# Attention accumulators: the rescaling of strand 2 moves from GpSimd to VectorE

## The edit

VectorE now rescales strands 0 and 2, GpSimd strands 1 and 3. The semaphore counts that VectorE and ScalarE wait for follow; the lists are read by both engines' loops shown above, and nothing else is different.

```diff
-                VECTOR_SCALES = (0,)
+                VECTOR_SCALES = (0, 2)
                 POOL_SCALES = [c for c in range(STRANDS) if c not in VECTOR_SCALES]
...
                         if done.exists:
                             if done.c in VECTOR_SCALES:
-                                dve.wait_ge(vector_scaled, done.w + 1)
+                                dve.wait_ge(vector_scaled, done.w * len(VECTOR_SCALES) + VECTOR_SCALES.index(done.c) + 1)
...
                             need(act, scaled, (U.w - 2) * len(POOL_SCALES))
-                            need(act, vector_scaled, U.w - 2)
+                            need(act, vector_scaled, (U.w - 2) * len(VECTOR_SCALES))
```

## What the kernel has to compute

```python
N, E = (2500, 82500)
H, D = (32, 8)
def _hgt_layer(x, Wk, Wq, Wv, Wa, Watt, Wmsg, pri, skip, src, dst, etype):
    ...
    k_e, q_e, v_e = (k[src], q[dst], v[src])
    ...
    a = (kw * q_e).sum(-1) * pri[:, etype].T / np.float32(np.sqrt(D))
    amax = jax.ops.segment_max(a, dst, num_segments=n)
    ea = jnp.exp(a - amax[dst])
    att = ea / jax.ops.segment_sum(ea, dst, num_segments=n)[dst]
    h = jax.ops.segment_sum(m * att[:, :, None], dst, num_segments=n).reshape(n, H * D)
    h = h @ Wa
    ...
```

## The kernel as it stood

| | |
|---|---|
| time, median of 3 runs | 4588.68 us (4584.68 to 4591.88) |
| time of the profiled execution | 4583.55 us |
| its span | 4581.8 us |
| 3700 to 4000 us, in the second attention stage | VectorE busy 267.57 us, GpSimd 253.16 us, TensorE 249.99 us, ScalarE 184.61 us |
| granted TensorE clock there | 1.00 |
| GpSimd rescaling t_AGG with t1a_factors, whole kernel | 258 times, 960 ns each, 247.6 us |

### Its profile

One profiled execution on the slowest core, in us unless ns is written; L12 is line 12 of the kernel. 1 busy time (PEld: TensorE's weight loads), 2 busy tenths in 40 slices (PEclk: granted clock), 3 DMA queues, 4 the chain that ended last, 5 costly groups with the idle time before them and its releaser, 6 DMA issues. The chain is left out here.

```text
span 4581.8 us, 80094 instructions
## 1 busy us (share of the span) xinstructions
PE 3587.0 (78%) x13488; PEld 2271.3 (50%) x13489; DVE 2861.9 (62%) x6307; ACT 1602.4 (35%) x5256; POOL 3215.7 (70%) x3280
## 2 busy tenths in 40 slices
PE   5877777777877877778888888885878888888883
PEld 3444444444443333346566656664556566566662
DVE  4033333333333333349888888887478888888886
ACT  1300000000000000026666666663156666666661
POOL 0077777774777777758888888884068888888881
PEclk9978888888677787779999999998989999999997
DMA  4344444443333333345555555552155555555560
GB/s 148 141 134 132 122 132 123 131 123 104 114 114 118 114 118 114 118 124 173 170 172 170 170 169 171 170 172 77 78 157 170 168 169 170 169 169 171 170 171 28
DMA packets 245247, 644.93 MB, mean 141 GB/s; under 512 B 62392, under 2 KB 102614, under 8 KB 239990
## 3 DMA queue, kind: packets, MB, share of 16 engines
q0 software_dynamic: 176128, 541.37, 40.8%
q1 hardware_dynamic: 60990, 76.21, 5.0%
q10 hardware_dynamic: 7992, 26.02, 1.5%
HBM read 575.94 MB, written 67.44 MB: 140 GB/s over the span
## 5 line engine op out<-in xcount | busy, mean ns | idle before, releaser
L1002 POOL DMA_INDIRECT c_rows<-table,c_index x1368 | 1308.0, 956 | 601.4 <-issue 306.7
L1086 PE MATMUL bank<-c_rows,c_onehot 128*128 128x256 f32 x2736 | 1078.8, 506 | 415.4 <-DMA c_rows<-table,c_index 311.5
L1086 PEld LDWEIGHTS bank<-c_rows,c_onehot 128*128 128x128 f32 x2736 | 543.3, 233 | 949.7 <-DMA c_rows<-table,c_index 438.9
L885 POOL DMA_INDIRECT t1a_rows<-table,t1a_index x688 | 701.7, 1020 | 363.2 <-ACT t1a_index L867 199.4
L1030 DVE TENSOR_TENSOR OWN<-OWN,bank 128x256 f32 x684 | 288.1, 421 | 1032.9 <-PE bank L1086 990.1
L885 POOL DMA_INDIRECT t0a_rows<-table,t0a_index x688 | 697.2, 1013 | 209.9 <-issue 124.0
L1355 PE MATMUL bank<-t0a_weighted,t0a_onehot 128*128 128x288 f32 x1376 | 400.3, 414 | 22.7 <-DVE t0a_weighted L1293 20.9
L1355 PE MATMUL bank<-t1a_weighted,t1a_onehot 128*128 128x288 f32 x1376 | 400.2, 414 | 21.2 <-DVE t1a_weighted L1293 18.7
L1326 PE MATMUL bank<-OWN,t0a_turned_onehot 128*128 x1376 | 376.4, 397 | 30.9 <-issue 23.7
L1326 PE MATMUL bank<-OWN,t1a_turned_onehot 128*128 x1376 | 375.1, 395 | 31.4 <-issue 24.3
L1287 DVE TENSOR_TENSOR t_AGG<-t_AGG,bank 128x288 f32 x688 | 306.3, 445 | 5.7 <-POOL t_AGG L1229 3.5
(11 more groups left out here) (299 smaller groups left out, 5452.2 us busy)
## 6 DMA issues: line engine op xcount, KB each, us to landing
c_rows<-table,c_index POOLq DMA_INDIRECT x1368, 2.8
table<-p_stage ACTq DMA_DIRECT2D x20, 1024.0 KB, 3.9
table<-c_stage SPq DMA_DIRECT2D x20, 1024.0 KB, 4.4
t0a_resets<-step_resets SPq DMA_DIRECT2D x344, 32.1 KB
t1a_resets<-step_resets SPq DMA_DIRECT2D x344, 32.1 KB
t0a_rows<-table,t0a_index POOLq DMA_INDIRECT x688, 3.6
t1a_rows<-table,t1a_index POOLq DMA_INDIRECT x688, 3.6
table<-c_stage SPq DMA_DIRECT2D x20, 512.0 KB, 3.2
```

The source lines that it names most:

```text
L885: nc.gpsimd.indirect_dma_start(out=rows[:, U.slot, u, 0:width], out_offset=None, in_=table, in_offset=bass.IndirectOffsetOnAxis(ap=index_n ...
L1002: nc.gpsimd.indirect_dma_start(out=rows[:, U.slot, u, :], out_offset=None, in_=table, in_offset=bass.IndirectOffsetOnAxis(ap=index_now[:, ...
L1086: last = nc.tensor.matmul(bank[U.r % 2][:, 0:D], onehot[:, U.slot, u, :], rows[:, U.slot, u, :], start=(u == 0), stop=(u == STEPS - 1))
```

## Forecast, written ahead of the run

GpSimd was taken to pace the attention stages, VectorE after the change: 13.15 - 0.50 + 0.2 - 0.2 = 12.65 us a round, plus 0.1 us for new waits. Saving 0.4 us over 172 rounds, about 70 us, gave 4518 us, range 4478 to 4568.

## Measured

The kernel now needs 3.1% less time.

The change makes the kernel faster: 4443.31 us (median of 4, 4438.83 to 4446.1) against 4587.94 us before on the same chip, a ratio of 0.9685 with a 95% interval of [0.9672, 0.9699], or 144.6 us less. The profiled execution took 4438.83 us, with a span of 4437.1 us. The time lies outside the predicted 4478 to 4568 us: the direction was right, the gain twice as large as forecast.

What follows compares the result with a forecast made beforehand.

Steps and rivals of the forecast that it cites:

- The main cause: Attention stages: GpSimd sets the pace, its round of 13.1 us being the whole period; the change takes off one 0.97 us rescale.
- GpSimd's own round: Attention stages: eight gathers, each with a 0.25 us gap, plus rescales; one rescale fewer drops it to about 12.15 us.
- VectorE's slack: VectorE, attention stages: 0.50 us a round spent waiting for gathered rows that a saturated GpSimd asked for late; should go.
- VectorE becomes the limit: Attention stages after the change: GpSimd's round drops to about 12.15 us, so VectorE limits, at 12.65 us a round.
- the added rescale: VectorE, first unit of a round: strand 2's rescale costs 0.46 us plus about 0.2 us idle ahead, 0.66 us.
- wait for gathered rows, and the message multiply's stretching: VectorE, per round: the 0.50 us wait goes and 0.2 us of multiply stretching comes back.
- wait for ScalarE's weights: VectorE, before a round's first messages: the 0.45 us wait is filled by the added rescale.
- new waits between TensorE and VectorE: Attention stages: an allowance of 0.1 us a round for waits the change might bring.
- It fills that wait: VectorE, first unit of a round: strand 2's rescale fills the 0.45 us wait for ScalarE, costing net 0.2 us.
- What stretches the message multiply: VectorE's multiply averages 0.80 us against 0.68 alone, stretched to 1.17 by an overlapping GpSimd rescale; 0.2 us a round back.

## Afterwards

### Why the direction was right and the size wrong

A round is four units of 256 edges: eight gathers and some rescales on GpSimd, four message multiplies on VectorE. The two attention stages have 172 rounds.

**The main cause.** GpSimd paced the attention stages before, and the change takes one of its three rescales a round away. With that rescale left out and given to nobody the kernel was 183.5 us faster (ratio 0.9602), 1.07 us in each of 172 rounds; with the rescale added on VectorE and GpSimd left as it was, it took 4588.07 us against 4599.72 us, no slower. The change does both and gained 144.6 us (ratio 0.9685). The prediction named this cause, and it holds. A stretch of GpSimd's timeline before shows why the step is so direct (start us, us, engine, idle before):

```profile
2706.31 0.99 POOL L885 DMA_INDIRECT t0a_rows<-table,t0a_index  x1 [0.15 <-issue]
2707.60 0.95 POOL L885 DMA_INDIRECT t0a_rows<-table,t0a_index  x1 [0.30 <-issue]
2708.57 1.15 POOL L1229 TENSOR_TENSOR t_AGG<-t_AGG,t0a_factors 128x288 f32 x1
2709.88 0.99 POOL L885 DMA_INDIRECT t0a_rows<-table,t0a_index  x1 [0.16 <-issue]
2711.17 1.12 POOL L885 DMA_INDIRECT t0a_rows<-table,t0a_index  x1 [0.30 <-DVE t_AGG L1287]
```

From 3500 to 4100 us before, every gap is one of these: 0.305 us between gathers, 0.157 us behind a rescale, 0.017 us ahead of it. None is longer, so GpSimd never waited. A rescale that leaves takes its 0.971 us and two short gaps along and puts one gap between gathers in their place: 0.971 + 0.017 + 0.157 - 0.305 = 0.84 us, and the round went from 13.15 to 12.31 us. That the two agree so closely is in part luck, since the instructions that stayed also changed, by amounts that cancel (see GpSimd's own round below). With the change, too, only one gap of 600 us is longer than these, so GpSimd still paced.

**VectorE's slack: right.** The prediction held that VectorE was waiting for a GpSimd that was late, 0.50 us a round for gathered rows. With VectorE's own rescale left out the kernel gained only 0.4%, and the wait for rows grew from 23.2 to 41.5 us in the same 600 us; with the change it is gone.

**The step that failed: "VectorE becomes the limit", at 12.65 us a round.** The prediction let GpSimd's round fall to 12.15 us and took VectorE, with the added rescale, to be slower than that. With the change a round takes 12.31 us, and it is GpSimd that works through it without a pause, while VectorE still idles for 9.1 us in 600 ahead of its rescales. VectorE can do the same work faster: with strands 0 and 1 on VectorE, the same counts, a round took 12.0 us, and with three rescales on VectorE 11.8 us. The terms behind 12.65 us can be set beside the distances from one VectorE start to the next, per round, over 2250 to 2850 us of both traces (GpSimd set the pace in both, so the last column shows what VectorE fitted into GpSimd's round):

| part of a round | predicted | measured |
|---|---|---|
| wait for gathered rows, and the message multiply's stretching (multiply to the next unit's first product) | -0.70 us | 2.95 to 2.18: -0.77 us |
| the added rescale (first product to reduction) | +0.66 us | 3.57 to 3.65: +0.08 us |
| wait for ScalarE's weights (addition to message multiply) | -0.45 us | 1.90 to 1.45: -0.45 us |
| the one-element instruction of line 1278 | none | 0.13 to 0.51: +0.38 us |
| scans | none | 1.53 to 1.48: -0.05 us |
| new waits between TensorE and VectorE | +0.10 us | none seen |
| sum | -0.4 us | -0.81 us |

The largest mis-sized term is the added rescale: +0.66 us in the sum, +0.08 us measured. It was priced at its recorded 0.46 us and an idle time of 0.2 us ahead. VectorE's instructions overlap in the records: the rescale lasts 0.45 us and the next one starts 0.37 us after it. And it falls where the reduction has to wait for the product before it anyhow: product to reduction is 0.71 us without a rescale between them, and 0.60 + 0.37 us with one as a rule. Idle time ahead of VectorE's rescales is met at 25 of 98 of them. The other product-to-reduction distances also shortened, from 0.77 to 0.71 us on average.

**"It fills that wait": true and worth almost nothing.** The prediction let the added rescale fill VectorE's wait for ScalarE's weights, 0.45 us a round, and so cost only 0.2 us net. That wait did vanish, but with the rescale of strand 1 moved in place of strand 2's, which leaves that wait at 18.6 us in 600, the kernel took 4398.22 us (ratio 0.9562), 1.3% less than with the change. In the kernel before, filling the wait alone bought about 0.3%. The wait was slack beside GpSimd.

**GpSimd's own round: 12.15 us predicted, 12.30 us measured.** The prediction gave every gather a gap of 0.25 us. That is a mean of the 0.305 and 0.157 us above, and with fewer rescales more gathers have the longer one: 105.0/391 = 0.269 us, 0.15 us a round more. The rescales got shorter (971 to 923 ns, 0.10 us a round) and the gathers longer (1023 to 1034 ns, 0.09 us), which cancels.

**What stretches the message multiply: misread.** The prediction took its 1.17 us to come from a GpSimd rescale that overlaps it, and expected 0.2 us a round back with one rescale fewer. But that multiply starts at 2708.01 us, inside the gather that ends at 2708.55, and the rescale starts only at 2708.57 (both in the lines above). The multiply ends 0.63 us after the gather. With the change the gathers stayed, and the multiply's mean fell only from 812 to 795 ns over 3500 to 4100 us, 0.07 us a round. The same is seen in the trace with the change, a stretch of the timeline of both engines (start us, us, engine):

```profile
2654.38 0.95 POOL L885 DMA_INDIRECT t0a_rows<-table,t0a_index  x1 [0.30 <-issue]
...
2654.86 1.10 DVE L1293 TENSOR_TENSOR t0a_weighted<-t0a_rows,t0a_weighted 128x512 f32<-128x512 f32 x1
...
2655.35 1.16 POOL L1229 TENSOR_TENSOR t_AGG<-t_AGG,t0a_factors 128x288 f32 x1
...
2655.89 0.67 DVE L1255 TENSOR_TENSOR t0a_rows<-t0a_rows,bank 128x512 f32<-128x512 f32 x1
```

VectorE's multiply starts inside GpSimd's gather, overlaps it by 0.47 us and takes 0.42 us longer than its 0.68 us alone: it ends 0.63 us after the gather (2655.96 and 2655.33). GpSimd's rescale, started at 2655.35, in turn ends at 2656.51, 0.55 us after the multiply: it takes 1.16 us, where 0.70 us is its shortest in this trace. Each looks as if most of its work began when the other ended, and that VectorE's two SBUF inputs matter in this was tested: with one input of the multiply taken from PSUM (ones in place of the softmax weights) the multiply took 677 ns and not 795, the gathers 972 and not 1034, GpSimd's rescales 805 and not 923, and the kernel 0.9462 of the time before. The Trainium skill, page "SBUF — State Buffer", section "Who interferes with whom", says that a VectorE instruction with two SBUF inputs contends with a GpSimd instruction that reads SBUF, and that the order of issue decides which of the two is blocked; these rows agree, the later one being 0.42 and 0.46 us longer than at its shortest. The Trainium skill's page "Perfetto Trace Analysis", section "Optimizing Scalar/DVE Operations", warns that moving work between these two engines might not help. Here it did, by 3.15%, since GpSimd had no slack and VectorE had some.

What stays open is why strand 1 is the better one to move. With strands 0 and 1 on VectorE 3 of 200 message multiplies last longer than 720 ns, against 81 of 195 with the change, and the gathers take 973 ns and not 1034, so the engines hold each other up less. But which meetings that placement avoids follows from how the two sequences fall into step, and no run took that apart.

### What to carry to other kernels

An engine's busy and idle time always add up to the period, so look at the lengths of its gaps: if every gap has the same length as others of its kind, the engine is not waiting, whatever the profile names as what ended the gap. An engine that never waits is the one to relieve: count the gaps that change with the move, and price the work that another takes over by the distance from start to start there, with and without it, not by its recorded duration. A wait on an engine that is not the pacing one is worth nothing by itself: here filling it gained about 0.3%, and the placement that left it open was 1.3% faster. Before GpSimd and VectorE are traded against each other, compare both engines' mean durations with their shortest: what lies between them is, here, at least in part time lost where they meet, and it changes with every move.

### What the runs showed that was not expected

- Where an operand lies can be worth as much as moving an instruction: the message multiply with its second factor (filled with ones) in PSUM and not in SBUF, the same shape and waits, took the kernel from a ratio of 0.9685 to 0.9462, 2.3%.
- GpSimd's indirect gathers take part in the exclusion: they last 0.95 us when undisturbed and up to 1.43 us in the trace with the change, and shortened by 62 ns on average when only VectorE's multiply lost its second SBUF input.
- A VectorE instruction of one element per partition became long: line 1278 took 209 ns before, 596 ns with the change, 449 ns with strand 2's rescale left out, and 215 ns again with strands 0 and 1 on VectorE. With the change the instruction after it starts in one round at 2649.45 us, just as a gather ends (2648.48 + 0.95 us). Since it overlapped gathers in the trace before as well and was not held, what makes the difference stays open.
- Both engines can look full at once without either being at the limit of its undisturbed instructions. From the shortest distances between starts in the trace with the change, I estimate 11.0 us a round for VectorE's instructions and 11.1 us for GpSimd's, against the 12.3 us measured.
